# Two-layer gated block: a new order of VectorE's round in the mixing stage, and inverse denominators from ScalarE

## The diff under test

In M, round g now runs `slots_of(g-2)` right after `exponents(g, 0)`; `chosen_experts(g-1)` stands before `divided(g)`; the reciprocals are gone from DVE. ACT takes the logarithm of both halves of `w_d` and the exponential of its negative, r, in a new `inverses(g)` behind the exponential of the softmax. `divided` multiplies `w_d` and `w_n` by r (four instructions of 128x512) and forms (w_d r - 2)(w_n r), a Newton step with the sign turned, which `less_gate`, minus the gate, undoes in `residual`. In H0 the voids go from ACT's queue to SP's, one behind each `h_x` load, and the sums of six token tiles start two tiles later.

```diff
-            j = max(j, sum_at["a"][t] + 4)
+            j = max(j, sum_at["a"][t] + (6 if t % GT == 0 and not late else 4))
...
+                    if L is L0 and nb <= m < nb + L1.tiles // VT:
+                        sp.dma_start(default_rows["b"][m - nb], default_tiles).then_inc(void1_st, 16)
...
+            sp.wait_ge(void1_st, 16 * (L1.tiles // VT))
...
-                    if voids_too:
-                        for v in range(EACH):
-                            void_slots(EACH * (b - 1) + v)
...
+            def inverses(g):
+                near = w_ex[:, :, 0].rearrange("p c b t -> p c (b t)")
+                act.wait_ge(wk_d, g + 1)
+                act.activation(near, w_d[:].rearrange("p c b t -> p c (b t)"), ACT.Ln).then_inc(wk_r, 1)
+                act.wait_ge(wk_r, 2 * g + 1)
+                act.activation(near, near, ACT.Exp, scale=-1.0).then_inc(wk_r, 1)
...
                     exponentials_of(L1, g - 1)
+                if g < NG:
+                    inverses(g)
...
-                    dve.reciprocal(w_d[:, c], w_d[:, c])
...
+                dve.wait_ge(wk_r, 2 * g + 2)
                 for c in range(KC):
...
+                    dve.tensor_tensor(w_d[:, c], w_d[:, c], w_ex[:, c, 0], ALU.mult)
+                    dve.tensor_tensor(w_n[:, c], w_n[:, c], w_ex[:, c, 0], ALU.mult)
...
-                    m = dve.tensor_tensor(w_y[:, c], w_n[:, c], w_d[:, c], ALU.mult)
+                    m = dve.scalar_tensor_tensor(w_y[:, c], w_d[:, c], -2.0, w_n[:, c], ALU.add, ALU.mult)
...
                     exponents(g, 0)
+                if g >= 2:
+                    slots_of(L1, g - 2)
                 if g:
                     residual(g - 1)
...
-                if g < NG:
-                    denominators(g)
                 if g:
                     less_largest(L1, g - 1)
+                if g:
+                    chosen_experts(L1, g - 1)
                 if g < NG:
                     divided(g)
-                if g:
-                    chosen_experts(L1, g - 1)
+                if g == NG:
                     slots_of(L1, g - 1)
```

More of the change, by code:

```diff
@@ L228, in flamingo @@
             w_d = s_("w_d", [P, KC, GB, SEQ])
+            less_gate = s_("less_gate", [P, 1])
             w_m = s_("w_m", [P, GB, SEQ])
@@ L305, in flamingo @@
                 row_st=[sem(f"row_st{n}{s}") for s in range(RS)],
-                x_in=[sem(f"x_in{n}{s}") for s in range(NB)],
+                x_in=[sem(f"x_in{n}{s}") for s in range(NB_OF[n])],
                 ix_ready=sem(f"ix_ready{n}"),
@@ L328, in flamingo @@
         wk_exp = sem("wk_exp")
+        wk_d = sem("wk_d")
+        wk_r = sem("wk_r")
         wk_scale = sem("wk_scale")
@@ L345, in flamingo @@
         k_done = sem("k_done")
-        k_used = sem("k_used")
         w_in = sem("w_in")
@@ L482, in _ @@
                 v_load(g)
-            default_rows = xs_d["a"].rearrange("(n p r) c -> n p (r c)", p=P, r=VT)
+            default_rows = {L.name: xs_d[L.name].rearrange("(n p r) c -> n p (r c)", p=P, r=VT) for L in (L0, L1)}
+            default_tiles = void_d[0:VT * P].rearrange("(p r) c -> p (r c)", p=P)
             def voids_in(g):
@@ L490, in voids_in @@
                 for i in range(upto[g - 1] if g else 0, upto[g]):
-                    sp.dma_start(default_rows[i], void_d[0:VT * P].rearrange("(p r) c -> p (r c)", p=P))\
-                      .then_inc(void0_st[g % 2], 16)
+                    sp.dma_start(default_rows["a"][i], default_tiles).then_inc(void0_st[g % 2], 16)
             voids_in(0)
@@ L1211, in turn @@
                              ps[0:h1, 4 + s % 2, 0:L.NC * P]).then_inc(q["ht_ready"], 1)
[L1213 to L1220, removed]
                 def token_in(t):
@@ L1232, in experts, with body @@
                 first_tokens = {step: t for t, step in sum_at["a"].items()} if L is L0 else {}
-                def body(b, first, voids_too):
-                    if voids_too:
-                        for v in range(EACH):
-                            void_slots(EACH * (b - 1) + v)
+                def body(b, first):
                     for s in range(TD):
@@ L1248, in experts @@
                 act.preload_act_table(ACT.Silu)
[L1249 to L1255, removed]
+                for b in range(L.tiles // TD):
+                    body(b, b == 0)
                 n = L.tiles
@@ L1261, in _ @@
             experts(L0)
-            act.wait_ge(void1_st, 16 * (L1.tiles // VT))
             end_stage(act, "H0")
@@ L1895, in over_time, with divided @@
                 dve.drain()
-                dve.tensor_tensor(w_n[:, c], w_n[:, c], w_m[:], ALU.add)
-            def denominators(g):
-                dve.drain()
+                m = dve.tensor_tensor(w_n[:, c], w_n[:, c], w_m[:], ALU.add)
+                if c == KC - 1:
+                    m.then_inc(wk_d, 1)
+            def divided(g):
+                dve.wait_ge(wk_r, 2 * g + 2)
                 for c in range(KC):
-                    dve.reciprocal(w_d[:, c], w_d[:, c])
-            def divided(g):
+                    dve.tensor_tensor(w_d[:, c], w_d[:, c], w_ex[:, c, 0], ALU.mult)
+                    dve.tensor_tensor(w_n[:, c], w_n[:, c], w_ex[:, c, 0], ALU.mult)
                 dve.drain()
@@ L1913, in residual @@
                 dve.scalar_tensor_tensor(group_of(g, x_res), ps[:, 0:2, :].rearrange("p a n -> p (a n)"),
-                                         tgate[:, 1:2], group_of(g, x_res), ALU.mult, ALU.add).then_inc(wk_yu, 1)
+                                         less_gate[:, 0:1], group_of(g, x_res), ALU.mult, ALU.add).then_inc(wk_yu, 1)
                 dve.drain()
@@ L1923, in _ @@
             dve.tensor_scalar(minus[:], ident[:], -1.0, None, ALU.mult)
+            dve.tensor_scalar(less_gate[:], tgate[:, 1:2], -1.0, None, ALU.mult)
             dve.drain()
```

## The program it belongs to

```python
no = jnp.maximum(o, u + kt)
A = jnp.exp(o - no)
E = jnp.exp(u + kt - no)
y = (A * p + E * vt) / (A * q + E)
no2 = jnp.maximum(w + o, kt)
A2 = jnp.exp(w + o - no2)
E2 = jnp.exp(kt - no2)
return ((A2 * p + E2 * vt, A2 * q + E2, no2), y)
```

## Baseline

| | |
|---|---|
| median of 3 runs | 2469.28 us (2464.15 to 2471.64) |
| profiled execution, its time | 2472.92 us |
| its span in the trace | 2470.9 us |
| mean granted TensorE clock | 0.849 of 2.4 GHz |
| busy: PE, DVE, ACT, POOL | 71%, 54%, 28%, 42% of the span |

### Its profile

One profiled execution on the slowest core, in us unless ns is written; L12 is line 12 of the kernel. 1 busy time (PEld: TensorE's weight loads), 2 busy tenths in 40 slices (PEclk: granted clock), 3 DMA queues, 4 the chain that ended last, 5 costly groups with the idle time before them and its releaser, 6 DMA issues. The chain is left out here.

```text
span 2470.9 us, 36082 instructions
## 1 busy us (share of the span) xinstructions
PE 1766.2 (71%) x9338; PEld 1254.6 (51%) x9338; DVE 1322.3 (54%) x3675; ACT 700.5 (28%) x1956; POOL 1042.4 (42%) x1023
## 2 busy tenths in 40 slices
PE   2969954866726999999996654554207888998983
PEld 1447733544414776666673332332206777777772
DVE  5023324444404566767675877767523546676664
ACT  1412211211102333333332232223103444444441
POOL 4040004365641333333332055666663555565552
PEclk9989976877868999999997866666558999999997
DMA  4544379742224768777643053322654557787875
GB/s 144 203 106 94 85 235 331 259 155 78 94 75 137 260 219 276 258 244 275 220 149 122 26 198 109 113 104 96 224 191 134 160 147 243 239 277 239 267 232 182
DMA packets 243971, 444.65 MB, mean 180 GB/s; under 512 B 92432, under 2 KB 174480, under 8 KB 241040
## 3 DMA queue, kind: packets, MB, share of 16 engines
q1 hardware_dynamic: 167680, 221.29, 29.0%
q0 software_dynamic: 47376, 136.26, 15.0%
q10 hardware_dynamic: 28736, 85.01, 9.7%
HBM read 281.09 MB, written 237.60 MB: 210 GB/s over the span
## 5 line engine op out<-in xcount | busy, mean ns | idle before, releaser
L957 PE MATMUL ps<-w_all,h_xT 128*128 x2112 | 557.3, 387 | 43.4 <-ACT h_xT L1195 35.7
L705 POOL DMA_INDIRECT y_b<-h_y,h_ix x320 | 320.3, 1001 | 267.8 <-DVE h_y L1738 138.2
L974 PE MATMUL ps<-w_all,h_hT 89*128 (+1 forms) x1472 | 423.6, 392 | 1.1 <-ACT h_hT L1210 0.3
L957 PEld LDWEIGHTS ps<-w_all,h_xT 128*128 128x128 f32 x2112 | 348.5, 193 | 103.5 <-issue 59.9
L705 POOL DMA_INDIRECT y_a<-h_y,h_ix x208 | 207.0, 995 | 402.5 <-DVE h_y L1738 384.2
L688 POOL DMA_INDIRECT xs_b<-h_x,slot_of x256 | 270.9, 1058 | 240.9 <-DVE slot_of L1589 165.4
L1738 DVE TENSOR_SCALAR h_y<-ps,h_sum 128x256 f32<-128x256 f32 x528 | 253.5, 480 | 72.7 <-PE ps L974 40.4
L688 POOL DMA_INDIRECT xs_a<-h_x,slot_of x192 | 188.5, 982 | 181.3 <-DVE slot_of L1589 90.5
L1195 ACT COPY h_xT<-ps 128x256 f32<-128x256 f32 x528 | 196.6, 372 | 218.8 <-PE ps L950 166.2
L974 PEld LDWEIGHTS ps<-w_all,h_hT 89*128 89x128 f32 (+1 forms) x1472 | 241.5, 193 | 33.4 <-issue 3.6
L950 PE MATMUL ps<-ident,h_x 128*128 128x128 f32 x1056 | 206.5, 277 | 63.0 <-DMA h_x<-xs_b 48.7
(11 more groups left out here) (240 smaller groups left out, 2322.4 us busy)
## 6 DMA issues: line engine op xcount, KB each, us to landing
xs_b<-void_d ACTq DMA_DIRECT2D x40, 1128.0 KB
h_x<-xs_b SPq DMA_DIRECT2D x80, 564.0 KB
xs_a<-void_d SPq DMA_DIRECT2D x26, 1128.0 KB
h_x<-xs_a SPq DMA_DIRECT2D x52, 564.0 KB
h_c<-y_a ACTq DMA_DIRECT2D x28, 768.0 KB
w_all<-in_exp SPq DMA_DIRECT2D x6, 2560.0 KB
h_x<-y_b SPq DMA_DIRECT2D x28, 512.0 KB
s_b<-y_b SPq DMA_DIRECT2D x28, 512.0 KB
```

The source lines that it names most:

```text
L705: pool.indirect_dma_start(y_d[L.name], bass.IndirectOffsetOnAxis(ap=h_ix[:, s:s + 1], axis=0), h_y[:, s % YB, :], None).then_inc(q["y_st"] ...
L957: m = pe.matmul(ps[:, 2 + s % 2, 0:2 * L.H], h_xT[:, s % 2, c, :], w_all[:, bass.ds(e * L.W + c * 2 * L.H, 2 * L.H)], start=(c == 0), stop ...
L974: m = pe.matmul(ps[:, 6 + s % 2, 0:D], h_hT[0:w, s % 2, j, :], w_all[0:w, bass.ds(e * L.W + L.up0 + j * D, D)], start=(j == 0), stop=(j == ...
```

## A guess before measuring

M was taken as bound by a cycle of POOL's batch and DVE's slots, H0 by PE. M's -19.8 and H0's -14 took the profiled 2472.9 to 2439, or 2435 us allowing 3.6 for the median; range 2402 to 2480.

## Timing with the edit

Faster: a run takes 1.2% less time than it did.

The changed kernel took 2441.07 us in the median of four executions (2431.3 to 2447.9), the kernel before 2470.46 in the same comparison: a ratio of 0.9881, 95% interval 0.9841 to 0.9921. The forecast was 2435. Ratios leave out executions in a slower state of the chip, of which there was one, in experiment 2. The profiled execution of the changed kernel took 2440.8 us.

A forecast was written before the change was run, and what follows sets the result against it.

The forecast's parts named there:

- M: Mixing stage: six intervals of 52.0 instead of 54.45 us, with the first and last rounds' terms, sum to -19.8 us.
- H0: Voids leaving ACT's queue save PE 11.4 us of waits for `h_c` and 2.5 for `h_xT`: -14 us.
- a quarter of PE's 9.1 us for `h_xT`: In H0, 2.5 us of PE's waits for ACT's `h_xT` were given to the void issues.
- The upper bound of 20.5: Largest gain allowed in H0, in us: PE's waits for `h_c` and for `h_xT` both gone whole.
- The chain of DVE: In M, DVE's steps of a round, added up to the quotient without the stall ahead of L1528, take 46.2 us.
- The cover over ACT's inverses: In M, DVE's choice of experts hides ACT's logarithm and exponential, 3.4 to 5.9 us with two loads.
- What remains is the stall ahead of L1528: In M, DVE's stall in the choice of experts stays at 5.75 us a round, making the round 52.0.
- rival 2: M's round does not shorten, staying at 54.4 us: total 2450; chance 0.22 together with H0 at nothing.
- The lock that I weighed: DVE and GpSimd share ports under an exclusive lock; by it alone DVE's stall in M would reach the batch's end.
- Rival 4: Voids delay SP's loads, so H0 gains 0 with M as forecast: 2449; chance 0.22 together with no shorter round.
- rival 3: In M, DVE's stall lasts as in the last round (2478) or to the batch's end (2490): slower, 2484; chance 0.18.
- The last group: In M, the last batch and the last group's choice remain as they are, with no gain or loss.

The follow-up runs named there:

- experiment 2: The changed kernel with the ranks of layer 1 made by 8 wide matmuls in place of 14 small ones; ratio 0.9822 to the kernel before.
- experiment 8: The kernel before with only the 40 voids moved to SP's queue, one behind each load of rows; 2450.7 us.
- experiment 1: The changed kernel with POOL's first four batches held until the fourth group's slots, so three rounds run with POOL at rest; 2569 us.
- experiment 5: The changed kernel run again with no edit; 2443.5 us, ratio 0.9858 to the kernel before.
- experiments 6 and 9: POOL pauses before a batch's last four transfers until the next ranks: on the changed kernel (0.9764); on the kernel before with voids on SP, old order (0.9767).

## Afterwards

### Why the prediction came out

The total was right by luck, since two of its terms were off in opposite directions: H0 brought 25 us instead of 14, M 2 to 7 instead of 20.

- **H0, mis-sized.** The place was right: the waits for `h_c` are gone, and experiment 8 shows the voids alone do it. I gave a quarter of PE's 9.1 us for `h_xT` to the issues; all of it went, and of PE's 13.7 for `h_h` 9.5 with it. The upper bound of 20.5 left that second wait out. These two are 18.6 of the 24.9 us; the other 6 are not assigned, and whether ACT's time for the issues or the order in its queue cost them is not shown. No load of `h_x` came late.
- **The chain of DVE, right.** 46.2 us was the sum without stalls; 46.8 stand in the changed kernel less its wait, 47.8 in the quiet rounds of experiment 1. The cover over ACT's inverses held: DVE never waited for them. The Trainium skill, "ScalarE: Activation LUTs", section "Table sets: the hidden batching unit", has logarithm and exponential share one load; here the trace shows two, at 1547.32 and 1549.68, 1.28 each.
- **The step that failed is "What remains is the stall ahead of L1528".** It was put at 5.75 us in every round. It measured 1.7 us over all rounds of the first profile and 13.3 in experiment 5, and another wait took its place, which was no rival: the ranks' semaphore, 4.2 to 9.6 us late in six of eight rounds, behind which the slots now stand at the start of the round. In four of these six it came 1.6 to 2.9 us after POOL's last transfer, in two while POOL still issued. So batch (44.6) + 2 + slots (6.4) + start of the next (0.5) = 53.5, the round shown. That is rival 2 by its time, by another mechanism. The lock that I weighed (the Trainium skill, "SBUF — State Buffer", section "Who interferes with whom") does not explain it: what is late by 9.6 us is PE's signal, not a DVE instruction. Nor would it hold DVE to the batch's end, as I had it, since the section gives the lock for one instruction, and POOL's transfers are single ones of 0.97 us with 0.30 between them.
- **Rival 4** (late loads) and **rival 3** (a stall to the batch's end, slower) did not come. Rival 3's first half did, for the slots; since they stand ahead of POOL's next batch only, the quotient was free of it.
- **The last group** I took as unchanged; it cost 10.3 us in one profile and nothing in the other.
- The reorder by itself is worth little: what it needs is POOL's pause, and with a pause the old order does as well (ratios of 0.9764 and 0.9767 in experiments 6 and 9).

Open is what begins the delay, and whether POOL's issuing or the packets of its transfers keep it up. Logits at mid batch were seen at once, ranks some 10 us later in it were not; a shorter burst of PE didn't help, and what one more of DVE does was not shown.

### What to carry to other kernels

Where two engines form a cycle, add up the wait that closes it, not the busy times: work taken off DVE moved into the wait for POOL. When a wait ends at the same distance from another engine's last instruction in round after round, hold that engine still for a few microseconds and see whether the wait moves with it. Here 40 large DMAs in the queue of ACT, which computes too, cost 25 us, more than the 11.4 us of waits for the load behind them: add up all the waits downstream.

### What the runs showed of the hardware

Semaphores that PE raised while POOL issued indirect DMAs could arrive late. In M of the changed kernel's first profile those of the ranks came 4.2 to 9.6 us late in six of eight rounds and the logits' once 30 us; in G0 of the kernel before the logits' came 12 to 15 us late in four rounds and one of the shared expert 46 us; in experiment 1, with four batches in a row, one of the ranks came 43.5 us late. Most came within 4 us of POOL's last transfer, at the batch's end or at a pause, some while it went on. Not all are late: logits that ended at 1545.89, in the midst of a batch, were seen at 1545.93. With POOL idle and the DMA engines at 396 GB/s the ranks came at once (experiment 1).
